# A mixture-of-experts layer on one core: first-use waits, eight output buffers, and the order of one routing pass

## The edit

The waits for counters of adds that have no predecessor are left out, there are eight output buffers and eight `meta` tiles, GpSimd itself waits for the adds of the tile four before ahead of adding a tile, and ScalarE normalises the last group's second slice right behind the first.

```diff
                 split_high(act, 2, raw_at(4))
                 normalise_slice(NG - 1, 0)
+                normalise_slice(NG - 1, 1)
                 routing_out(NG - 1, 0, 2)
                 high_parts(NG - 1, 0)
                 routing_out(NG - 1, 2, AFTER)
-                normalise_slice(NG - 1, 1)
+                high_parts(NG - 1, 1)
                 routing_out(NG - 1, AFTER, NQ)
-                high_parts(NG - 1, 1)
                 gate_exponential(NG - 1)
...
-            NX, NMETA, SPARE = 4, 4, 16
+            NX, NMETA, NYB, SPARE = 4, 8, 8, 16
...
-            yb = [sb(f"yb{n}", [CHUNK, NCH, D]) for n in range(NY)]
+            yb = [sb(f"yb{n}", [CHUNK, NCH, D]) for n in range(NYB)]
...
                         n, v = BODY * i + t, t % NY
+                        wait(pool, added[v], adds(v, i, t))
                         first = pool.value_load(one(tile_first, i, t), min_val=0, max_val=NT)
...
-                                in_=yb[v][:, c, :] if real else yb[v][0:SPARE, 0, :], in_offset=None,
+                                in_=yb[t % NYB][:, c, :] if real else yb[t % NYB][0:SPARE, 0, :], in_offset=None,
...
-                    wait(dve, added[t % NY], adds(t % NY, i, t - NY + 1))
+                    if not (first_body(i) and t < NYB):
+                        wait(dve, added[t % NY], adds(t % NY, i, t - NYB + 1))
                     dve.wait_ge(y_ready, n + 1)
                     for c in range(chunks(i, t)):
-                        last = V.tensor_scalar(yb[t % NY][:, c, :], bankY[v][:, c * D:(c + 1) * D],
+                        last = V.tensor_scalar(yb[t % NYB][:, c, :], bankY[v][:, c * D:(c + 1) * D],
...
                         before = t - NMETA
-                        wait(dve, added[before % NY], adds(before % NY, i, before + 1))
+                        if not (first_body(i) and before < 0):
+                            wait(dve, added[before % NY], adds(before % NY, i, before + 1))
```

## What the kernel has to compute

```python
logits = xf @ Wg
scores, idx = jax.lax.top_k(logits, 2)
weights = softmax(scores)
for k in range(2):
    buf = ...  # tokens of each expert in order of arrival, up to capacity
    h = einsum('ecd,edh->ech', xpad[buf], W1)
    ye = einsum('ech,ehd->ecd', h[..., :H] * silu(h[..., H:]), W2)
    out = out.at[buf.reshape(-1)].add(w_buf[..., None] * ye)
```

## Where the time went without the edit

| what | value |
|---|---|
| median of 3 runs | 1403.4 us (1398.62 to 1404.57) |
| profiled execution, its own time / span | 1400.4 / 1398.6 us |
| TensorE busy over the span | 1142.9 us (82%) |
| VectorE, ScalarE, GpSimd busy | 990.2, 570.5, 670.9 us |
| TensorE busy in 740 to 760, 760 to 780, 780 to 800 us | 1.04, 5.93, 6.75 of 20 us |
| TensorE busy in 800 to 820, 820 to 840, 840 to 860 us | 17.92, 17.89, 19.38 of 20 us |
| TensorE busy in 900 to 1398 us | 476.50 of 498 us |
| idle time of VectorE before L1506 (evacuation), 830 to 1398 us | 63.9 us, all put down to TensorE's bankY |
| busy share of the DMA engines, 760 to 780 and 780 to 800 us | 0.81 and 0.26 |

### Its profile

The page is one execution under the profiler, slowest core; times in us unless marked ns, Lnnn a source line. Parts: engine busy times, 40 slices in busy tenths (PEclk is TensorE's granted clock), DMA queues, the critical chain, the costliest instruction groups (busy, mean ns, idle before and its releaser), DMA issues. The chain is left out here.

```text
span 1398.6 us, 32402 instructions
## 1 busy us (share of the span) xinstructions
PE 1142.9 (82%) x9280; PEld 951.8 (68%) x9281; DVE 990.2 (71%) x2201; ACT 570.5 (41%) x1685; POOL 670.9 (48%) x536
## 2 busy tenths in 40 slices
PE   5898796979798988762541489999999999999995
PEld 5676575757576776541331378888888888888995
DVE  5117946898999999999896375666666666666663
ACT  2434354535435455521332153444444444444442
POOL 1000221465566766655776454444444444454544
PEclk9899798999898898785765799999999999999998
DMA  9069997565657474549512534444445444444442
GB/s 320 2 175 318 299 306 222 154 175 147 197 135 210 119 191 104 143 116 254 166 55 71 134 50 65 53 66 55 58 59 65 52 63 57 62 55 63 61 62 29
DMA packets 210997, 174.43 MB, mean 125 GB/s; under 512 B 118296, under 2 KB 194502, under 8 KB 210912
## 3 DMA queue, kind: packets, MB, share of 16 engines
q1 hardware_dynamic: 166592, 114.66, 34.1%
q0 software_dynamic: 34064, 33.81, 14.9%
q10 hardware_dynamic: 10256, 24.88, 4.9%
HBM read 69.39 MB, written 87.89 MB: 112 GB/s over the span
## 5 line engine op out<-in xcount | busy, mean ns | idle before, releaser
L1462 POOL DMA_INDIRECT out<-yb,meta x175 | 277.2, 1584 | 309.5 <-DMA out<-yb,meta 172.0
L145 POOL DMA_INDIRECT expert_inputs<-slot_rows,slots x176 | 226.4, 1287 | 68.3 <-issue 60.3
L1489 ACT ACTIVATE silu<-bankG 128x256 f32<-128x256 f32 (+1 forms) x368 | 137.2, 373 | 284.4 <-PE bankG L1572 283.5
L1531 DVE TENSOR_TENSOR hidden<-silu,bankU 128x256 f32<-128x256 f32 (+1 forms) x368 | 149.9, 408 | 132.0 <-PE bankU L1572 88.2
L1220 PE MATMUL bankK<-normedT,conv_w 128*128 128x333 f16 x1296 | 228.9, 335 | 13.2 <-DVE normedT L760 7.8
L1220 PEld LDWEIGHTS bankK<-normedT,conv_w 128*128 128x128 f16 x1296 | 138.5, 109 | 84.9 <-DVE normedT L760 9.1
L800 DVE TENSOR_TENSOR prod<-window_values,kb 128x960 f32<-128x960 f32 (+1 forms) x135 | 175.5, 1306 | 3.4
L1585 PE MATMUL bankY<-expert_weights,hidden_high 128*128 x700 | 172.4, 246 | 0.9
L1485 ACT CAST hidden_high<-hidden 128x256 f16<-128x256 f32 (+1 forms) x368 | 142.9, 388 | 73.0 <-DVE hidden L1531 72.0
L1586 PE MATMUL bankY<-expert_weights,hidden_high 128*128 x700 | 172.7, 247 | 0.0
L1587 PE MATMUL bankY<-expert_weights,hidden_low 128*128 x700 | 172.2, 246 | 0.0
(11 more groups left out here) (210 smaller groups left out, 2436.3 us busy)
## 6 DMA issues: line engine op xcount, KB each, us to landing
patches<-in_x SPq DMA_DIRECT2D x16, 1536.0 KB, 8.6
expert_inputs<-slot_rows ACTq DMA_DIRECT2D x6, 3430.0 KB, 20.9
token_rows<-rowbuf SPq DMA_DIRECT2D x32, 492.0 KB
window_values<-token_rows SPq DMA_DIRECT2D x32, 264.0 KB, 6.1
hidden_group<-token_rows SPq DMA_DIRECT2D x32, 264.0 KB, 7.2
window_values<-token_rows SPq DMA_DIRECT2D x32, 192.0 KB, 6.8
kb<-token_rows SPq DMA_DIRECT2D x32, 148.5 KB, 4.9
token_rows<-rowbuf SPq DMA_DIRECT2D x32, 148.0 KB
```

Of the source, the lines that this page charges most:

```text
L145: nc.gpsimd.indirect_dma_start(out=xslots[:, :], out_offset=bass.IndirectOffsetOnAxis(ap=idx[g % 2][:, k, r:r + 1], axis=0), in_=xrow[g % ...
L1462: nc.gpsimd.indirect_dma_start(out=out[:, :], out_offset=bass.IndirectOffsetOnAxis(ap=to, axis=0), in_=yb[v][:, c, :] if real else yb[v][0 ...
L1531: V.tensor_tensor(hf[j % 2][:, 0:s], sg[j % 2][:, 0:s], bankU[j][:, 0:s], ALU.mult)\
```

## A guess before measuring

The prediction took TensorE to bound the expert stage, with the change acting only at its beginning and just ahead of it. Sum: 1403.4 - 20.9 + 2 - 0.5 = 1384 us, range 1377 to 1392.

## Measured

Faster: a run takes 1.5% less time than it did.

The changed kernel takes 1380.2 us, the median of 4 runs (1378.59 to 1382.06). The kernel before took 1401.0 us in 4 runs (1397.18 to 1404.57), one run more than the three whose median was 1403.4. The ratio is 0.9852, with a 95% interval of 0.9819 to 0.9886, so between 16 and 25 us of 1401 are gone. The profiled execution took 1382.06 us, its span is 1380.3 us, where the kernel before had 1400.4 and 1398.6 us.

What follows compares the result with a forecast made beforehand.

Steps and rivals of the forecast that it cites:

- That eight buffers and GpSimd's own wait are worth nothing: Expert stage, 900 to 1398 us: TensorE busy 476.5 of 498 us, so four further buffers and GpSimd's wait change nothing.
- That all of TensorE's 20.9 us go: Start of expert stage: first product at 768.8 us, not 791.65; gate there at 770.4, wanted at 772.4; 20.9 us gained.
- That 2 us come back as waits for the transfers of tiles 1 and 2: Start of expert stage: transfers issued among weight loads filling the DMA engines until about 779 us; TensorE may wait 2 us.
- That the two normalisations in a row gain 0.5 us: Router, ahead of the expert stage: first transposed copies 2.3 us later at most, a 1.7 us stall removed; 0.5 us gained.
- The strongest way to a slower kernel: Tiles wait on crowded transfers as long as on the counter, stage starts some 2 us later: 1405 us; slower, chance 0.02.

Runs made afterwards that it cites:

- another kernel with the old order: The kernel before with only the first-body waits for adds that have no predecessor left out; 1381.2 us, ratio 0.9858.

## Afterwards

### Why the time came out as forecast, and which of its terms were off

The main cause is one wait. In the kernel before, VectorE stood for 26.8 us ahead of its first instruction of the expert stage, for a counter that GpSimd started with a small DMA behind 19 scatters, 1.28 us apart but for the first, which took 3.25 us; TensorE used up what it could do without VectorE and stood for 20.9 us. With only these first waits left out, and four buffers and the old order kept, the kernel took 1381.2 us, ratio 0.9858 [0.9822, 0.9894]; the whole change took 1380.2 us, ratio 0.9852 [0.9819, 0.9886]. With all the rest of the change and the waits put back it took 1397.8 us, ratio 0.9983 [0.9959, 1.0007]. With the waits kept and the counters started ahead of the scatters it took 1385.4 us, ratio 0.9882 [0.9852, 0.9912]: the price was the counter's place in GpSimd's queue, not the wait.

This is how the Trainium skill, page "Perfetto Trace Analysis", section "Optimization Strategy", says to go about gaps: find them on the engine that limits the stretch, find the semaphore that it waits for and what updates it, and make that start sooner or end faster. The trace agrees: the stand of 20.9 us went when the update was started sooner, and also when VectorE's wait for it was left out.

The prediction's points, one by one:

- **That eight buffers and GpSimd's own wait are worth nothing**, since TensorE bounds the steady stage and VectorE waits there for TensorE. This held: the kernel with four buffers and without the first waits has no wait of VectorE for adds between 740 and 860 us, and from 860 to 1300 us TensorE is busy for 433.27 of 440 us before and 432.99 after.
- **That all of TensorE's 20.9 us go**, since the first product would be formed at 768.8 us and the gate be there at 770.4, ahead of the 772.4 at which TensorE wants it. This held: the product was formed at 769.3 us, and the waits of TensorE for ScalarE fell from 25.0 to 4.2 us.
- **That 2 us come back as waits for the transfers of tiles 1 and 2**, among weight loads. The waits came, for transfers behind weight loads, and their size was wrong: TensorE waited for 1.64 us and 1.79 us, 3.4 us in all. With the two weight loads issued behind the transfers of tiles 2 and 3 in place of tiles 0 and 1 both waits went. That edit also lets SyncE issue the two transfers 2.0 and 4.4 us sooner, so crowded DMA engines, which the forecast gave as the reason, are not shown to be it. The forecast had the engines full until about 779 us; in the changed kernel their busy share (which can come out above 1 in this view) was 1.47 from 781 to 783 us and 1.18 from 783 to 785, and tile 2's transfer, issued at 774.67 us, was used at 784.11. In the kernel before, the same transfer landed 6.5 us after its issue; why it took longer now, at the same place in the queue, isn't settled. The Trainium skill, page "DMA: Bandwidth & Descriptors", section "Issuing engines are not separate DMA queues", says that transfers started by SyncE, ScalarE or GpSimd run on the same 16 DMA engines and interleave. The trace agrees in its accounts: from 755 to 800 us it has 53.5% of the time of the 16 engines for the queue of the weight loads and tiles, and 17.2% for that of GpSimd's scatters.
- **That the two normalisations in a row gain 0.5 us.** The stall of 1.7 us in the router's chain went, and the copies were delayed by about 1.2 us. From the last sums to the expert stage it is 48.28 us against 48.58, so 0.3 us; another kernel with the old order had 48.91, so the size is known to some 0.3 us only.
- **What the sum left out is TensorE's clock** (the granted clock, 0.50 for 1.2 GHz and 1.00 for 2.4 GHz), in three places of the two profiled executions. In the kernel before, TensorE came out of its stand at 793.25 us at half clock. The windows of 2 us, TensorE alone (stretch and length, busy us and count, granted clock, DMA share, GB/s), of the kernel before:

```profile
769.00:771.00 2.00, 2.00 (x18) 0.91 0.98 240
...
793.00:795.00 2.00, 1.75 (x9) 0.50 0.10 10
795.00:797.00 2.00, 2.00 (x13) 0.59 0.02 0
797.00:799.00 2.00, 2.00 (x21) 1.00 0.00 0
...
825.00:827.00 2.00, 0.27 (x3) 1.00 0.00 0
827.00:829.00 2.00, 1.63 (x8) 0.59 0.00 0
829.00:831.00 2.00, 2.00 (x13) 0.55 0.50 57
```

and of the changed kernel:

```profile
767.00:769.00 2.00, 2.00 (x11) 0.50 0.96 332
769.00:771.00 2.00, 2.00 (x11) 0.50 0.99 248
771.00:773.00 2.00, 2.00 (x14) 0.66 1.66 276
773.00:775.00 2.00, 1.07 (x10) 1.00 0.86 160
```

First, tile 0 now runs longer at the lower level of 1.2 GHz: the clock is 0.50 until 771 us, where it was 0.91 from 769 before; from its first matmul to its last, tile 0 takes 7.20 us in place of 5.93, 1.3 us lost. Second, there is no second start from the lower level: from tile 1's beginning to tile 0's evacuation it is 6.64 us in place of 8.73, 2.1 us won. Third, in the kernel before a stand of 2.1 us at 825 us was followed by a stretch at half clock until about 831 us; the changed kernel has stands of 2.1 us at 799 and 808 us and keeps the full clock of 2.4 GHz behind both. There its lead grows from 17.1 to 18.5 us, 1.5 us won. Only the second goes with the change as far as the traces show: with all the rest of the change and the long stand put back it was 8.75 us, with the waits alone left out 6.64, with the counters started first 6.66. Tile 0 took 7.14, 7.00 and 5.82 us in these three, and the half-clock stretch behind a short stand came in the last of them too, so these terms vary from one execution to the next.

From these terms the lead of 18.5 us in the profiles adds up: 20.9 of the stand, less 0.4 for a first matmul that came 0.4 us later in the span (766.88 against 766.47), less 1.3 for tile 0 at half clock, less 1.6 for the wait ahead of tile 1, make the 17.5 us at tile 1's beginning (17.6 by these rounded terms); plus 2.1 for the second start that is gone, less 2.4 at tile 1 (of which 1.8 are the wait ahead of tile 2), less 0.1, plus 1.5 for the full clock at tile 5. The medians are 20.8 us apart, the two profiled executions 18.3; single runs of one kernel differ by 3.5 us and more, so what of the 1380.2 us against the forecast 1384 is the clock can't be settled from the times. Of these 3.8 us 2.4 are the start of the sum alone: it began at 1403.4 us, the median of three runs, and four runs gave 1401.0. In the sum of the forecast the clock's terms (1.3 lost, 3.6 won in the profiled executions) more than make up for the 1.4 us that the transfers took over the 2 us; that the total came so near is in part luck.

The strongest way to a slower kernel, that the first tiles would wait on crowded transfers for as long as they had waited on the counter, and that GpSimd's scatters would start the stage later, was there with 3.4 us of 20.9, as waits behind weight loads; the stage did not start later (48.28 us behind the last sums, 48.58 before).

### What to carry to other kernels

A wait that is always true in the steady loop can be false at its first turn: look in the list of waits for a single long one at a stage's beginning, and ask what the releaser stands behind in its own queue. Leaving a wait for a nonexistent predecessor out and starting its counter sooner are two cures of nearly one worth (1381.2 and 1385.4 us here), and the buffers that came with it were worth nothing measurable here. When a stage starts sooner, price again what stands ahead of its transfers in their queue and on the DMA engines at that new moment: here 3.4 us of a gain of 20.9 went to waits behind weight loads that had been harmless.

### What the runs showed of the hardware that was not expected

How TensorE's clock answered to a short stand differed, also within one execution. In the kernel before it stayed at full clock behind a stand of 2.08 us at 816 us and fell to half behind one of 2.10 us at 825 us; with the counters started first it stayed behind 2.02 us at 800 us and fell behind 2.11 us at 809 us (windows of 2 us below). In the four other kernels it stayed behind all eight stands of 2.07 to 2.11 us. Each kernel has one profiled execution, and what makes the difference was not tried.

```profile
808.00:810.00 2.00, 0.98 (x9) 1.00 0.55 52
810.00:812.00 2.00, 0.92 (x9) 1.00 0.00 0
812.00:814.00 2.00, 2.00 (x13) 0.54 0.51 57
```

The same stretch behind the stand, kernel with later weight loads:

```profile
804.00:806.00 2.00, 0.93 (x9) 1.00 0.56 58
806.00:808.00 2.00, 0.97 (x9) 1.00 0.48 49
808.00:810.00 2.00, 2.00 (x21) 1.00 0.54 57
```

And GpSimd's scatters and adds take longer to issue while VectorE splits an expert's weights (3.1 us each, line 130 below). In the changed kernel one scatter took 3.08 us where the one ahead of it took 0.97:

```profile
775.40 3.08 DVE L130 SCALAR_TENSOR_TENSOR expert_weights<-expert_weights 128x2816 f16<-128x2816 f32 x1
776.26 3.08 POOL L145 DMA_INDIRECT expert_inputs<-slot_rows,slots  x1 [0.30 <-issue]
```

With the weight loads issued later another split came during the scatters, at 788.84 us for 3.09 us, and the scatter begun at 789.25 us took 3.53 us.

In the six kernels every scatter or add that was begun during a split, 26 from 760 to 830 us, ended 0.85 to 1.54 us behind the split's end, and no other in that time took more than 1.9 us. Crowded DMA engines do not explain it: in the kernel before, where no split ran, the scatters from 775 to 781 us took 0.98 us each at a busy share of 1.06 to 1.18. The long first scatter of 3.25 us in the kernel before fell into such a split too, so by this estimate (3.25 less 0.98) some 2.3 us of VectorE's wait of 26.8 came from VectorE's own work. No run moved a split by itself.
